# Loading the x tiles once, as bf16, on GpSimd's DMA queue in a recurrent-layer and mixture-of-experts kernel

## The chip, the cores and the metric

The kernel runs on all eight cores of one Trainium2 chip. Every core runs the same program on its own two of the sixteen batch rows (2 x 2048 tokens), and no core waits for another. The time is that of the slowest core, in microseconds on the device.

## What is computed

For each token the layer normalises x, runs a selective-state recurrence over time on the normalised values, runs a feed-forward layer with one shared and seven routed experts on the same values, and adds the product of the two, gated, to x.

```python
# H = 1024, N = 16 states, I = 2816, 7 routed experts, top 2, T = 2048
xn = layernorm(x)
dt = softplus(xn @ W_dt.T + b_dt)
state_t = exp(dt_t * A) * state_{t-1} + dt_t * B * xn_t
s_t = (state_t * C).sum(-1) + D * xn_t
ffn = shared(xn) + sum_e w[:, e] * expert_e(xn)     # w: top 2 of the softmax of xn @ wr.T
expert(h) = (silu(h @ g.T) * (h @ u.T)) @ d.T
out = x + s * silu(ffn)
```

The expert weights are zero for all but the two chosen experts, but the kernel computes all eight experts for every token.

## The kernel before

The 4096 tokens of a core are cut into four units of 1024 tokens (UNITS = 4, units 0 to 3), each into eight tiles of 128 tokens (NT = 8). A unit goes through these stages:

- Layer norm, first part (`ln_steps_a`, lines 294 to 330), eight steps a tile: load the tile of x into `xt[i % 2]` (f32, two buffers), sum it on ScalarE (line 303), sum the squared deviations on ScalarE (line 310), and make the scale and bias in five small operations that end in `stats`. For unit 0 it runs at the very start. For the units 1 to 3 its steps are put into the list `pending` when the unit before reaches expert 5, ahead of that expert's recurrence.
- Layer norm, second part, and router (`ln_steps_b`, `router_steps`), at the start of a unit: load the same tile of x again into `xt[i % 2]`, normalise it to bf16 on ScalarE (line 341), transpose it on TensorE (line 348), copy it out into `xnT` (line 355), and work out the router's weights (lines 372 to 419, with an exponential on ScalarE, line 392). Tiles go in pairs, the second one two steps behind the first.
- `dt_slab`, eight times (TensorE line 433, ScalarE lines 441 and 445).
- Eight experts (`ffn_expert`). An expert has two halves of 11 blocks of 128 columns. For each block and each of two chunks of 512 tokens, TensorE makes `ps_gate` (8 matmuls, line 664) and `ps_up` (8 matmuls, line 675), ScalarE takes the tanh of the gate (line 684), and VectorE makes `act` of them (lines 689 and 696). There are two `ps_gate` and two `ps_up` buffers. Then two down passes (`hh` 0 and 1) of eight token tiles each (line 749), summed into `acc` by VectorE (line 722).
- After every block and chunk, and after every token tile of a down pass, `drain(1)` runs one step of `pending`. There are 22 of these in a half's blocks and 16 in its down passes, 38 in a half. The recurrence (lines 477 to 508) and the layer norm of the next unit are threaded between the matmuls in this way.

Each engine runs its instructions in program order, and so do the two that issue DMAs here: SyncE (SP) and GpSimd (POOL). A DMA instruction waits on its issuing engine until its buffer is free and its source is ready; what stands behind it in the program waits too. `p.sd_queue` hands out three semaphore streams on SP, `p.gd_queue` six on POOL; a DMA also waits for the last one on its own stream.

POOL issues all weight loads. Blocks of `wgu` have three buffers; the load made when block s starts is that of block s + 2, into the buffer that TensorE has just left. The down weights `wd` have five buffers. In unit 0 the weights come from f32 tensors and are cast on the way, and SP writes each one back to DRAM as bf16 (`wgu_bf`, `d_bf`) as soon as it has landed:

```python
                if u_i == 0:
                    dma(p.gd_queue, wgu[seq % NWB][:], wgu_hbm[e_i][...], [], [("wgu", seq % NWB)])
                    dma(p.sd_queue, wgu_bf[e_i][...], wgu[seq % NWB][:],
                        [("wgu", seq % NWB)], [("gbf", e_i, b)])
```

In the units 1 to 3 POOL loads the bf16 copies and SP issues nothing but the loads of x. Before all this, SP issues one copy of the whole of x to the output in DRAM, and POOL eight loads of constants. At the end, and during the next unit's `dt_slab`, `d_tile_calc` adds the gated product to the output by accumulating DMAs.

Of the kernel before, what the change touches and what calls it, by code (L numbers as in the profile page):

```python
# [7 lines left out]
F32 = mybir.dt.float32  # L8
BF16 = mybir.dt.bfloat16
AF = mybir.ActivationFunctionType  # L10
# [145 lines left out]
def build_nc(cfg: Cfg):  # L156
# [23 lines left out]
    for e in range(E):  # L180
# [10 lines left out]
    act = sb("act", [128, cfg.IH, UT], BF16)  # L191
# [2 lines left out]
    dtbf = sb("dtbf", [128, G, UT], BF16)  # L194
    wdtT = sb("wdtT_sb", [128, G, H], BF16)
    du = [sb(f"du{i}", [128, UT], F32) for i in range(2)]
    abuf = [sb(f"abuf{i}", [128, CH], F32) for i in range(3)]
    bbuf = [sb(f"bbuf{i}", [128, CH], F32) for i in range(2)]
    sbuf_s = [sb(f"sbuf{i}", [128, CH], F32) for i in range(2)]
    ysl = [sb(f"ysl{i}", [128, UT], F32) for i in range(2)]  # L200
# [5 lines left out]
    NWD = 5  # L206
    wd = [sb(f"wd{i}", [128, WDB, 512 if H >= 1024 else H], BF16)
          for i in range(NWD)]
    xt = [sb(f"xt{i}", [128, H], F32) for i in range(2)]
    xns = [sb(f"xns{i}", [128, H], BF16) for i in range(2)]  # L210
    stats = sb("stats", [128, 64], F32)
    rt = sb("rt", [128, 4 * (E - 1)], F32)
    rsc = sb("rsc", [128, 16], F32)
# [29 lines left out]
    def dma(stream_pick, dst_ap, src_ap, reads, writes, slow=False):  # L243
        q = stream_pick()
        if slow:
            p.op(q, reads, writes,
                 (lambda e, d=dst_ap, s=src_ap: e.dma_start(
                     out=d, in_=s, allow_slow_non_contiguous=True)))
        else:
            p.op(q, reads, writes,  # L250
                 (lambda e, d=dst_ap, s=src_ap: e.dma_start(out=d, in_=s)))  # L251
# [41 lines left out]

    def ln_steps_a(u, i, xrow0):
        bi = i % 2
        kx = ("xt", bi)
        kst = ("st", i)
        so = 8 * i
        st = []
        st.append(lambda: dma(p.sd_queue, xt[bi][:],  # L300
                              x_hbm[xrow0:xrow0 + 128, :], [], [kx]))
        st.append(lambda: p.op("act", [kx], [("xns", bi), kst],
             lambda e: e.activation(
                 out=xns[bi][:], in_=xt[bi][:], func=AF.Identity,
                 accum_out=stats[:, so + 0:so + 1])))
        st.append(lambda: p.op("act", [kst], [kst],
             lambda e: e.mul(stats[:, so + 1:so + 2],
                             stats[:, so + 0:so + 1], -1.0 / H)))
        st.append(lambda: p.op("act", [kx, kst], [("xns", bi), kst],
             lambda e: e.activation(  # L310
                 out=xns[bi][:], in_=xt[bi][:], func=AF.Square,
                 bias=stats[:, so + 1:so + 2],
                 accum_out=stats[:, so + 2:so + 3])))
        st.append(lambda: p.op("dve", [kst], [kst],
             lambda e: e.tensor_scalar(
                 out=stats[:, so + 3:so + 4], in0=stats[:, so + 2:so + 3],
                 scalar1=1.0 / H, scalar2=1e-5, op0=ALU.mult, op1=ALU.add)))
        st.append(lambda: p.op("act", [kst], [kst],
             lambda e: e.activation(
                 out=stats[:, so + 4:so + 5], in_=stats[:, so + 3:so + 4],  # L320
                 func=AF.Ln)))
        st.append(lambda: p.op("act", [kst], [kst],
             lambda e: e.activation(
                 out=stats[:, so + 5:so + 6], in_=stats[:, so + 4:so + 5],
                 func=AF.Exp, scale=-0.5)))
        st.append(lambda: p.op("dve", [kst], [kst],
             lambda e: e.tensor_tensor(
                 out=stats[:, so + 6:so + 7], in0=stats[:, so + 1:so + 2],
                 in1=stats[:, so + 5:so + 6], op=ALU.mult)))
        return st  # L330

    def ln_steps_b(u, i, xrow0):
        bi = i % 2
        kx = ("xt", bi)
        kst = ("st", i)
        so = 8 * i
        st = []
        st.append(lambda: dma(p.sd_queue, xt[bi][:],
                              x_hbm[xrow0:xrow0 + 128, :], [], [kx]))
        st.append(lambda: p.op("act", [kx, kst], [("xns", bi)],  # L340
             lambda e: e.activation(  # L341
                 out=xns[bi][:], in_=xt[bi][:], func=AF.Identity,
                 scale=stats[:, so + 5:so + 6], bias=stats[:, so + 6:so + 7])))

        def tr(e):
            last = None
            for j in range(G):
                last = e.transpose(ps_mbf[:, 128 * j:128 * (j + 1)],  # L348
                                   xns[bi][:, 128 * j:128 * (j + 1)],
                                   ident_bf[:])  # L350
            return last
        st.append(lambda: p.op("pe", [("xns", bi), K_CONST + ("idb",)],
                               [("ps_mbf",)], tr))
        st.append(lambda: p.op("dve", [("ps_mbf",)], [("xnT", i)],
             lambda e: e.tensor_copy(
                 out=xnT[:, :, 128 * i:128 * (i + 1)],
                 in_=ps_mbf[:, 0:128 * G].rearrange("p (g c) -> p g c", g=G))))
        return st
# [65 lines left out]
    def dt_slab(u, g):  # L424
        for c in range(NCH):
            xnT_keys = [("xnT", i) for i in range(NT)
                        if CH * c <= 128 * i < CH * (c + 1)]
            pk = ("ps_dn", c % 2)

            def mm(e, g=g, c=c, pk=pk):  # L430
                last = None
                for kk in range(G):
                    last = e.matmul(ps_dn[c % 2][:, 0:CH],  # L433
                                    wdtT[:, kk, 128 * g:128 * (g + 1)],
                                    xnT[:, kk, CH * c:CH * (c + 1)],
                                    start=(kk == 0), stop=(kk == G - 1))
                return last
            p.op("pe", xnT_keys + [("wdtT",)], [pk], mm)
            ka = ("a", (2 * g + c) % 3)
            p.op("act", [pk, K_CONST + ("bdt",)], [ka],  # L440
                 lambda e, g=g, c=c, ka=ka: e.activation(
                     out=abuf[ka[1]][:], in_=ps_dn[c % 2][:, 0:CH], func=AF.Exp,
                     bias=bdt_sb[:, g:g + 1]))
            p.op("act", [ka, K_CONST + ("ones",)], [("dtbf", g, c)],
                 lambda e, g=g, c=c, ka=ka: e.activation(
                     out=dtbf[:, g, CH * c:CH * (c + 1)], in_=abuf[ka[1]][:],
                     func=AF.Ln, bias=ones_col[:]))

    def scan_slab_thunks(u, g, first_unit_of_batch):
# [21 lines left out]
        thunks.append(t_init)  # L471

        def t_iter(n, c):
            ia = (n * NCH + c) % 3
            ka = ("a", ia)
            p.op("act", [("dtbf", g, c), K_CONST + ("A",)], [ka],
                 lambda e, g=g, c=c, n=n, ia=ia: e.activation(  # L477
                     out=abuf[ia][:], in_=dtbf[:, g, CH * c:CH * (c + 1)],
                     func=AF.Exp, scale=a_neg[:, g, n:n + 1]))
            ib2 = (n * NCH + c) % 2  # L480
            kb = ("b", ib2)
            p.op("act", [kdu, K_CONST + ("cb",)], [kb],
                 lambda e, ib2=ib2, g=g, n=n, c=c, gb=gb: e.activation(  # L483
                     out=bbuf[ib2][:], in_=du[gb][:, CH * c:CH * (c + 1)],
                     func=AF.Copy, scale=cb[:, g, n:n + 1]))
            isb = (n * NCH + c) % 2
            ks = ("s", isb)
            if c == 0:
                init_ap = carry[:, g, n:n + 1]
                init_key = ("carry", g)  # L490
            else:
                prev = (n * NCH + c - 1) % 2
                init_ap = sbuf_s[prev][:, CH - 1:CH]
                init_key = ("s", prev)
            p.op("dve", [ka, kb, init_key], [ks],
                 lambda e, ia=ia, ib2=ib2, isb=isb, init_ap=init_ap:
                 e.tensor_tensor_scan(  # L497
                     out=sbuf_s[isb][:], data0=abuf[ia][:],
                     data1=bbuf[ib2][:],
                     initial=init_ap, op0=ALU.mult, op1=ALU.add))  # L500
            p.op("dve", [ks, kysl], [kysl],
                 lambda e, isb=isb, c=c, gb=gb: e.tensor_tensor(  # L502
                     out=ysl[gb][:, CH * c:CH * (c + 1)],
                     in0=ysl[gb][:, CH * c:CH * (c + 1)],
                     in1=sbuf_s[isb][:], op=ALU.add))
            if c == NCH - 1:
                p.op("dve", [ks], [("carry", g)],
                     lambda e, isb=isb, g=g, n=n: e.tensor_copy(  # L508
                         out=carry[:, g, n:n + 1],
                         in_=sbuf_s[isb][:, CH - 1:CH]))  # L510
# [462 lines left out]
```

How the kernel before makes its waits and increments, by code:

```python
        def run(eng, body):  # L123
            for waits, emit, stream, inc in body_ops[body]:
                for s2, v2 in waits:
                    eng.wait_ge(sems[s2], v2)
                inst = emit(eng)
                if inst is not None:
                    inst.then_inc(sems[stream], inc)
            if body == "sync":
                for s2, v2 in final_stores:
                    eng.wait_ge(sems[s2], v2)
```

## Time and profile before

| | before |
|---|---|
| runs shown | 8136.4 and 9216.38 us, median 8676.39 us |
| the profiled execution's own time | 8137.65 us |
| its span (slowest core, core 5) | 8136.1 us |
| spans of the eight cores | 8109.7 to 8136.1 us |
| TensorE matmul busy | 7586.8 us (93%) |
| VectorE busy | 4777.1 us (59%) |
| ScalarE busy | 2533.8 us (31%) |
| GpSimd busy | 635.2 us (8%) |
| loads of x | 64 of 512 KB, all on SP |

The span runs from the first to the last instruction of the slowest core. Unit 0 lasts until 2156 us, and the units 1 to 3 about 1976 us each. A row of a timeline gives the start of an instruction (or of a run of equal ones) in us from the span's start, how long it took, engine and source line, operation, out <- in, and in brackets how long its engine had sat idle before it and what released it. `PE` is TensorE, `DVE` VectorE, `ACT` ScalarE, `POOL` GpSimd, `SPq` the DMA queue of SyncE.

### The profile page before, as it was taken

To read this page: it belongs to the slowest core of one execution; us is meant where nothing else is said; L and a number is where in the kernel's file an instruction comes from. 1 tells how busy PE (TensorE), PEld (TensorE's weight loads), DVE (VectorE), ACT (ScalarE), POOL (GpSimd) and SP (SyncE) were. 2 spreads that over 40 slices of the span, in tenths; PEclk is the share of its full clock that TensorE was granted. 3 is DMA by queue.
4 is the path that set the end of the run, shared out by engine and by line. 5 is a ranking of instruction groups with operands and counts; after the bars stand their busy time and mean duration, and the time that the engine had idled before them with its cause. 6 is when DMAs were issued, how large, how long until landed. Compare 5 with 4: busy or idle time off the path is not lost.

```text
span 8136.1 us, 104554 instructions; the slowest of 8 cores (8109.7 to 8136.1 us)
## 1 busy us (share of the span) xinstructions
PE 7586.8 (93%) x35136; PEld 3424.0 (42%) x35136; DVE 4777.1 (59%) x7090; ACT 2533.8 (31%) x4087; POOL 635.2 (8%) x1170
## 2 busy tenths in 40 slices
PE   1999999899899999999989999999997999999996
PEld 0444444344344444444434444444443444444443
DVE  1666554387466655448655666636756555666654
ACT  2433222243333322234342233323325222333321
POOL 0000000000010000000010000000001000000001
PEclk9999999999899999999989999999998999999998
DMA  8566766566522222222232222222223222222222
GB/s 165 125 147 142 161 147 146 136 142 145 117 82 75 73 79 74 76 94 75 70 85 73 76 74 73 71 92 83 73 76 74 76 74 74 76 71 76 69 84 58
DMA packets 209398, 768.26 MB, mean 94 GB/s; under 512 B 24128, under 2 KB 24128, under 8 KB 208496
## 3 DMA queue, kind: packets, MB, share of 16 engines
q0 software_dynamic: 160224, 572.82, 28.2%
q1 hardware_dynamic: 48656, 188.77, 6.9%
q8 instruction: 297, 4.87, 0.2%
q14 instruction: 221, 1.81, 0.1%
HBM read 746.82 MB, written 171.97 MB: 113 GB/s over the span
## 4 chain that ended last, share of the span: by engine, by line
PE 82%; DVE 8%; issue 5%; DMA 3%; another core or an unknown queue 1%; ACT 1%; DVEq 0%; POOL 0%; ACTq 0%; POOLq 0%; SPq 0%
PE ps_up L675 29%; PE ps_gate L664 29%; PE ps_up L749 12%; PE ps_dn L749 10%; DVE sbuf L497 4%; DVE acc L722 2%; DMA out<-sbuf 1%; DMA xt<-x 1%; PE ps_dn L433 0%; DMA wgub<-wgu 0%; DVE sbuf L786 0%; DVE carry L508 0%; DVE ysl L502 0%; DVEq L126 0%
## 5 line engine op out<-in xcount | busy, mean ns | idle before, releaser
L664 PE MATMUL ps_gate<-xnT,wgub 128*128 128x512 bf16 x11264 | 2672.7, 380 | 45.9 <-DVE tsb L689 45.7
L675 PE MATMUL ps_up<-xnT,wgub 128*128 128x512 bf16 x11264 | 2672.0, 380 | 16.2 <-DVE acc L722 16.2
L684 ACT ACTIVATE tsb<-ps_gate 128x512 f32<-128x512 f32 x1408 | 840.4, 597 | 4273.4 <-PE ps_gate L664 4271.3
L689 DVE SCALAR_TENSOR_TENSOR tsb<-tsb,ps_gate 128x512 f32<-128x512 f32 x1408 | 962.1, 683 | 1348.0 <-ACT tsb L684 1214.5
L664 PEld LDWEIGHTS ps_gate<-xnT,wgub 128*128 128x128 bf16 x11264 | 1103.5, 98 | 1384.6 <-issue 68.5
L675 PEld LDWEIGHTS ps_up<-xnT,wgub 128*128 128x128 bf16 x11264 | 1104.7, 98 | 1355.7 <-issue 34.9
L749 PE MATMUL ps_up<-wd,act 128*128 128x512 bf16 x5632 | 1316.5, 379 | 145.7 <-DVE acc L722 123.6
L749 PE MATMUL ps_dn<-wd,act 128*128 128x512 bf16 x5632 | 1313.1, 379 | 3.2 <-DVE acc L710 0.6
L696 DVE SCALAR_TENSOR_TENSOR act<-tsb,ps_up 128x512 bf16<-128x512 f32 x1408 | 968.1, 688 | 375.6 <-PE ps_up L675 264.4
L483 ACT ACTIVATE bbuf<-du,cb 128x512 f32<-128x512 f32 x1024 | 731.1, 714 | 615.8 <-DVE sbuf L497 583.1
L722 DVE SCALAR_TENSOR_TENSOR acc<-ps_dn,wtok,acc 128x512 f32<-128x512 f32 x448 | 324.9, 746 | 997.3 <-PE ps_dn L749 997.3
L749 PEld LDWEIGHTS ps_up<-wd,act 128*128 128x128 bf16 x5632 | 538.5, 98 | 854.6 <-issue 233.9
L749 PEld LDWEIGHTS ps_dn<-wd,act 128*128 128x128 bf16 x5632 | 546.4, 98 | 671.5 <-issue 33.9
L502 DVE TENSOR_TENSOR ysl<-ysl,sbuf 128x512 f32<-128x512 f32 x1024 | 709.1, 692 | 110.6 <-DVE sbuf L497 5.0
L477 ACT ACTIVATE abuf<-dtbf,a_neg 128x512 f32<-128x512 bf16 x1024 | 727.8, 711 | 0.0
L497 DVE TENSOR_TENSOR_SCAN sbuf<-abuf,carry,bbuf 128x512 f32<-128x512 f32 x512 | 653.5, 1276 | 1.8 <-ACT bbuf L483 1.8
L497 DVE TENSOR_TENSOR_SCAN sbuf<-abuf,sbuf,bbuf 128x512 f32<-128x512 f32 x512 | 653.9, 1277 | 0.0
L251 POOL DMA_DIRECT2D wgub<-wgubf x528 | 279.7, 530 | 3319.9 <-PE ps_up L675 3231.8
L722 DVE SCALAR_TENSOR_TENSOR acc<-ps_up,wtok,acc 128x512 f32<-128x512 f32 x448 | 321.6, 742 | 0.5 <-issue 0.5
L251 POOL DMA_DIRECT2D wd<-dbf x288 | 153.2, 543 | 1832.4 <-PE ps_up L749 1743.9
L348 PE MATMUL ps_mbf<-ident_bf,xns 128*128 128x128 bf16 x256 | 30.7, 295 | 192.2 <-ACT xns L341 192.2
L251 POOL DMA_DIRECT2D wgub<-wgu x176 | 92.9, 528 | 1233.7 <-PE ps_up L675 1216.8
(74 smaller groups left out, 1313.2 us busy)
## 6 DMA issues: line engine op xcount, KB each, us to landing
wgub<-wgubf POOLq DMA_DIRECT2D x528, 512.0 KB, 3.5
wd<-dbf POOLq DMA_DIRECT2D x192, 512.0 KB, 4.8
wgub<-wgu POOLq DMA_DIRECT2D x176, 512.0 KB, 7.1
wgubf<-wgub SPq DMA_DIRECT2D x176, 512.0 KB, 5.5
wd<-dbf POOLq DMA_DIRECT2D x96, 384.0 KB, 4.8
xt<-x SPq DMA_DIRECT2D x64, 512.0 KB, 4.2
wd<-dT POOLq DMA_DIRECT2D x64, 512.0 KB, 9.3
dbf<-wd SPq DMA_DIRECT2D x64, 512.0 KB, 6.6
```

The lines of the kernel that those rows point to most:

```text
L251: (lambda e, d=dst_ap, s=src_ap: e.dma_start(out=d, in_=s)))
L477: lambda e, g=g, c=c, n=n, ia=ia: e.activation(out=abuf[ia][:], in_=dtbf[:, g, CH * c:CH * (c + 1)], func=AF.Exp, scale=a_neg[:, g, n:n + 1]))
L483: lambda e, ib2=ib2, g=g, n=n, c=c, gb=gb: e.activation(out=bbuf[ib2][:], in_=du[gb][:, CH * c:CH * (c + 1)], func=AF.Copy, scale=cb[:, g, ...
L497: e.tensor_tensor_scan(out=sbuf_s[isb][:], data0=abuf[ia][:], data1=bbuf[ib2][:], initial=init_ap, op0=ALU.mult, op1=ALU.add))
L502: lambda e, isb=isb, c=c, gb=gb: e.tensor_tensor(out=ysl[gb][:, CH * c:CH * (c + 1)], in0=ysl[gb][:, CH * c:CH * (c + 1)], in1=sbuf_s[isb] ...
L664: last = e.matmul(GROT[ri][:], wgu[seq % NWB][:, kk, 0:128], xnT[:, kk, CH * c:CH * (c + 1)], start=(kk == 0), stop=(kk == G - 1))
L675: last = e.matmul(UROT[ri][:], wgu[seq % NWB][:, kk, 128:256], xnT[:, kk, CH * c:CH * (c + 1)], start=(kk == 0), stop=(kk == G - 1))
L684: lambda e, it=it, c=c, ri=ri: e.activation(out=tsb[(it * NCH + c) % 2][:], in_=GROT[ri][:], func=AF.Tanh, scale=0.5))
L689: lambda e, it=it, c=c, ri=ri: e.scalar_tensor_tensor(out=tsb[(it * NCH + c) % 2][:], in0=tsb[(it * NCH + c) % 2][:], scalar=1.0, in1=GROT ...
L696: e.scalar_tensor_tensor(out=act[:, lt, CH * c:CH * (c + 1)], in0=tsb[(it * NCH + c) % 2][:], scalar=0.5, in1=UROT[ri][:], op0=ALU.mult, o ...
L722: e.scalar_tensor_tensor(out=acc[:, tg, HH * hh:HH * (hh + 1)], in0=DROT[di][:, 0:HH], scalar=wtok[:, tg, e_idx - 1:e_idx], in1=acc[:, tg, ...
L749: last = e.matmul(DROT[di][:, 0:HH], act[:, kt_g - it0, 128 * tg:128 * (tg + 1)], wd[(nblk_hh * hh + bidx) % NWD][:, kk, 0:HH], start=(kt_ ...
```

## The change

- The two f32 buffers `xt` go, and one bf16 buffer `xb16` comes that holds all eight tiles of a unit (16 KB a partition in place of 8 KB).
- The load of x in `ln_steps_a` goes to POOL's queue, and the DMA casts f32 to bf16.
- The load of x in `ln_steps_b` goes; the normalisation reads `xb16`, which still holds the tile.
- The three ScalarE passes over x read bf16 in place of f32.
- The number of `abuf` buffers gets a name, NAB, and stays 3.

```diff
-    abuf = [sb(f"abuf{i}", [128, CH], F32) for i in range(3)]
+    NAB = 3
+    abuf = [sb(f"abuf{i}", [128, CH], F32) for i in range(NAB)]
...
-    xt = [sb(f"xt{i}", [128, H], F32) for i in range(2)]
     xns = [sb(f"xns{i}", [128, H], BF16) for i in range(2)]
+    xb16 = sb("xb16", [128, NT, H], BF16)
...
     def ln_steps_a(u, i, xrow0):
         bi = i % 2
-        kx = ("xt", bi)
+        kx = ("xb16", i)
...
-        st.append(lambda: dma(p.sd_queue, xt[bi][:],
+        st.append(lambda: dma(p.gd_queue, xb16[:, i, :],
                               x_hbm[xrow0:xrow0 + 128, :], [], [kx]))
...
-                 out=xns[bi][:], in_=xt[bi][:], func=AF.Identity,
+                 out=xns[bi][:], in_=xb16[:, i, :], func=AF.Identity,
...
-                 out=xns[bi][:], in_=xt[bi][:], func=AF.Square,
+                 out=xns[bi][:], in_=xb16[:, i, :], func=AF.Square,
...
     def ln_steps_b(u, i, xrow0):
         bi = i % 2
-        kx = ("xt", bi)
...
-        st.append(lambda: dma(p.sd_queue, xt[bi][:],
-                              x_hbm[xrow0:xrow0 + 128, :], [], [kx]))
-        st.append(lambda: p.op("act", [kx, kst], [("xns", bi)],
+        st.append(lambda: p.op("act", [("xb16", i), kst], [("xns", bi)],
              lambda e: e.activation(
-                 out=xns[bi][:], in_=xt[bi][:], func=AF.Identity,
+                 out=xns[bi][:], in_=xb16[:, i, :], func=AF.Identity,
```

## Rows read from the trace of the kernel before

**Rows 1.** The chain that ended last: shares of the span by engine (profile page).

```profile
PE 82%; DVE 8%; issue 5%; DMA 3%; another core or an unknown queue 1%; ACT 1%; DVEq 0%; POOL 0%; ACTq 0%; POOLq 0%; SPq 0%
```

**Rows 2.** Spans and mean granted TensorE clock of the fastest and slowest core.

```profile
core 1: 8109.7 us, clock 0.986
core 5: 8136.1 us, clock 0.985
```

**Rows 3.** Waits, core 5, 1300 to 1720: us in total, times, longest us.

```profile
PE ps_gate L664 <- DVE tsb L689: 29.4, 4, 11.4
```

**Rows 4.** TensorE timeline, core 5: expert 5's start, unit's end, in units 0, 1.

```profile
1396.15 1.89 PE L664 MATMUL ps_gate<-xnT,wgub 128*128 128x512 bf16 x8
...
2156.12 0.60 PE L519 MATMUL ps_m<-ident_f,ysl 128*128 128x128 f32 x4
...
3422.81 1.89 PE L664 MATMUL ps_gate<-xnT,wgub 128*128 128x512 bf16 x8
...
4131.90 0.60 PE L519 MATMUL ps_m<-ident_f,ysl 128*128 128x128 f32 x4
```

**Rows 5.** TensorE timeline, core 1: expert 5's start and the end of unit 0.

```profile
1396.55 1.89 PE L664 MATMUL ps_gate<-xnT,wgub 128*128 128x512 bf16 x8
...
2130.79 0.60 PE L519 MATMUL ps_m<-ident_f,ysl 128*128 128x128 f32 x4
```

**Rows 6.** Timelines by engine, core 5, unit 0, expert 5: around one load of x.

```profile
1465.77 1.89 PE L664 MATMUL ps_gate<-xnT,wgub 128*128 128x512 bf16 x8
...
1466.54 0.53 POOL L251 DMA_DIRECT2D wgub<-wgu  x1 [6.38 <-PE ps_up L675]
...
1473.84 0.38 SPq L251 DMA_DIRECT2D xt<-x  x1
...
1482.28 1.06 ACT L303 ACTIVATE xns<-xt 128x1024 bf16<-128x1024 f32 x1 [10.47 <-DMA xt<-x]
...
1484.85 3.50 PE L664 MATMUL ps_gate<-xnT,wgub 128*128 128x512 bf16 x8 [5.10 <-DVE tsb L689]
```

**Rows 7.** POOL's timeline; DMA issues (KB each, us to landing) in unit 0, expert 5.

```profile
1396.92 1.58 POOL L251 DMA_DIRECT2D wd<-dT  x3 [21.97 <-PE ps_up L749]
...
wd<-dT POOLq DMA_DIRECT2D x1, 384.0 KB, 10.2
...
wgub<-wgu POOLq DMA_DIRECT2D x22, 512.0 KB, 7.2
...
wgub<-wgu POOLq DMA_DIRECT2D x1, 512.0 KB, 11.2
```

**Rows 8.** DMA issues, 3400 to 3640 and 3423 to 3426 (unit 1, expert 5).

```profile
wgub<-wgubf POOLq DMA_DIRECT2D x22, 512.0 KB, 3.6
...
wd<-dbf POOLq DMA_DIRECT2D x1, 384.0 KB, 5.3
```

**Rows 9.** Timeline of POOL and ScalarE, core 5, the first 180 us.

```profile
108.45 0.53 POOL L251 DMA_DIRECT2D wd<-dT  x1 [13.90 <-DMA cb<-bmat]
...
122.95 1.06 ACT L303 ACTIVATE xns<-xt 128x1024 bf16<-128x1024 f32 x1 [28.00 <-DMA xt<-x]
...
157.53 1.04 ACT L303 ACTIVATE xns<-xt 128x1024 bf16<-128x1024 f32 x1
...
161.05 1.23 ACT L341 ACTIVATE xns<-xt,stats 128x1024 bf16<-128x1024 f32 x1
...
169.90 2.36 ACT L341 ACTIVATE xns<-xt,stats 128x1024 bf16<-128x1024 f32 x2
...
177.97 2.36 ACT L341 ACTIVATE xns<-xt,stats 128x1024 bf16<-128x1024 f32 x2
```

**Rows 10.** ScalarE's timeline at the start of unit 1: the second pair's normalisations.

```profile
2164.64 2.36 ACT L341 ACTIVATE xns<-xt,stats 128x1024 bf16<-128x1024 f32 x2
```

**Rows 11.** Two groups of the profile page's list: busy us, mean ns | idle before.

```profile
L483 ACT ACTIVATE bbuf<-du,cb 128x512 f32<-128x512 f32 x1024 | 731.1, 714 | 615.8 <-DVE sbuf L497 583.1
...
L477 ACT ACTIVATE abuf<-dtbf,a_neg 128x512 f32<-128x512 bf16 x1024 | 727.8, 711 | 0.0
```

More of the change, by code:

```diff
@@ L438, in dt_slab @@
             p.op("pe", xnT_keys + [("wdtT",)], [pk], mm)
-            ka = ("a", (2 * g + c) % 3)
+            ka = ("a", (2 * g + c) % NAB)
             p.op("act", [pk, K_CONST + ("bdt",)], [ka],
@@ L473, in t_iter @@
         def t_iter(n, c):
-            ia = (n * NCH + c) % 3
+            ia = (n * NCH + c) % NAB
             ka = ("a", ia)
```

## The prediction

> **What bounds the kernel now.** I read the chain that ended last first: 82% of it is TensorE and 3% is DMA [rows 1], so only what makes TensorE wait counts, and a load matters only where a wait for it reaches TensorE. Second, the waits by place. TensorE does not wait for x directly. But in expert 5 of unit 0 it waits four times, 29.4 us in all, for VectorE's gate step [rows 3]; unit 1 has no such wait there. To size the whole of it I compared the same work in two units: from expert 5's first matmul to the unit's end core 5 takes 2156.12 - 1396.15 = 759.97 us in unit 0 and 4131.90 - 3422.81 = 709.09 us in unit 1 [rows 4]. The excess of 50.9 us holds the four waits, two like them in the down passes, and six slow restarts after them (eight matmuls take 3.50 us where they took 1.89 [rows 6]). In core 1 the stretch takes 2130.79 - 1396.55 = 734.24 us [rows 5], an excess of 25.2. Take each core's excess off its span [rows 2] and they are level: 8136.1 - 50.9 = 8085.2 and 8109.7 - 25.2 = 8084.5. So the cores differ by this stage and by little else.
>
> Third, one such wait step by step [rows 6]. TensorE starts block 8 at 1465.77; call it T. POOL then issues the weight load of block 10 at T+0.8. In SP's program the write-back of that same weight stands ahead of the load of x, so SP can't issue x before the weight has landed: x goes out at T+8.1 and ScalarE has it at 1482.28, T+16.5. ScalarE's tanh stands behind the sum over x in its program, VectorE's gate step behind the tanh, and TensorE, out of `ps_gate` buffers, stops for 5.10 us. Had x landed by 1482.28 - 5.10 = 1477.18, that is T+11.4, TensorE would not have stopped. All my estimates of this stage go by that limit.
>
> **The change, part by part.**
>
> *The load moves from SP to POOL.* In POOL's program x stands behind the weight load that goes out at T+0.8, which takes 0.53 us to issue [rows 6], so x goes out at about T+1.3, 6.8 us earlier than now. Nothing else keeps it there: the readers of that tile of `xb16` were done at the start of the unit, and the DMA six before, on the same stream, has landed. What is late next? x now stands in the DMA queue of the f32 weights, so I count from their landing. A weight load takes 7.2 us in the middle and 11.2 in the worst row [rows 7]. For what x adds I use the burst of three `wd` loads: 2.75 MB of f32, first issued at 1396.92, the third at 1396.92 + 2 x 0.53 = 1397.98 and landed 10.2 later, 11.3 us in all [rows 7]; 0.5 MB of x then takes 2.1 us. So x lands at T + 0.8 + 7.2 + 2.1 = T+10.1, 1.3 us within the limit, and in the worst row at T+14.1, 2.7 beyond it.
>
> Eight tiles with eight steps each put x's loads at blocks 0, 4 and 8 of expert 5's first half, two into its down passes, and at blocks 1, 5 and 9 of the second half, each after a block's first chunk, as in the row. Block 0 is special: x stands behind the burst itself, which lands at 1408.2, so x lands at about 1410.3 = T+14.1 with T = 1396.15. That is 2.7 us late, and with a restart of 3.50 - 1.89 = 1.6 it costs 4.3. Of the other five I take one as late as the worst row, another 4.3, since the slowest of eight cores sets the time. The two in the down passes go out early in their pass, and I leave nothing for them. Remaining excess 8.6, bounds 0 (none late) and 6 x 4.3 = 25.8 (all late). **Gain 50.9 - 8.6 = 42.3 us.**
>
> *The units 1 and 2* run the same steps for their next unit. There SP is free today and x comes early. Afterwards x goes out at T+1.3 behind a bf16 weight that takes 3.6 us [rows 8], landing at about T+0.8+3.6+2.1 = T+6.5; behind the three `wd` loads of block 0, whose last takes 5.3, at about T + 0.7 + 1.1 + 5.3 + 2.1 = T+9.2. Both are within T+11.4: ScalarE waits a little, TensorE does not. Cost 0, covered by the second `ps_gate` buffer; were that cover gone, each of the 12 loads in blocks would cost its lateness plus 1.6.
>
> *POOL's extra issues* are 32 of 0.53 us, 17 us in 8136, in stretches where POOL waits for TensorE (6.38 us before the weight load shown [rows 6]): 0. A weight load pushed back by 0.53 us has slack: landing at T+0.8+7.2 = T+8 it is wanted only two blocks after T.
>
> *The start.* Unit 0's first part begins when x lands at 122.95 and its eight tiles end at 161.05, 38.10 us [rows 9]. With x at hand a tile takes 161.05 - 157.53 = 3.52 us, so eight take 28.2: the two `xt` buffers cost 9.9 us. With eight buffers the loads run ahead. In the second part the first pair takes 169.90 - 161.05 = 8.85 and the next 8.07, so 0.8 us hang on its reload. **Gain 10.7 us.** Against it: POOL's x stands behind the constants. POOL is free at 108.45, when `cb` has landed after a wait of 13.90 [rows 9]; the next constant, at that pace, lands at 122.4, and x, 2.1 behind it in the queue, at 124.4, a loss of 1.5. If x isn't held by the queue it lands at best 3.6 us after 108.45, a gain of some 11 more. The nearest row is today's own landing, so I keep 122.95. The first weights now stand behind eight loads of x, 8 x 2.1 = 17 us from 108.45 on; the first block wants them only after the whole second part, which begins at 161.05 today: 0.
>
> *The reload in the second part* at the starts of units 1 to 3 goes. There the pair of normalisations already runs back to back, 2.36 us for two [rows 10], so no load is waited for: 0, although half the reads of x disappear.
>
> *bf16 in place of f32 into ScalarE.* A pass of 512 columns takes 711 ns from bf16 and 714 from f32 [rows 11]: 0.
>
> **Sum.** 42.3 + 10.7 = 53.0 us. From the profiled execution's 8137.65 us (span 8136.1 and 1.6 around it) this leaves 8084.7, forecast **8085 us**. Of the two runs shown, 8136.4 and 9216.38, the profiled one agrees with the lower; the median, 8676.39, lies between and no execution is near it. My number is for an execution like the profiled one.
>
> **A page beside these rows.** The Trainium skill, "DMA: Bandwidth & Descriptors", section "Anatomy of one DMA — SWDGE (gpsimd) path", gives 2.0 us plus bytes over 436 GB/s for a DMA from GpSimd; by it, as an estimate, weight and x together (1.6 MB) need 5.6 us and the block-0 burst with x (3.4 MB) 9.8, both within the limit. The rows show 7.2 for the weight alone and 11.3 for the burst without x, and I go by them. The same page, section "Queues, rings and completion order", speaks against the change: an engine consumes a ring in order but takes turns between rings packet by packet, so x in the weights' ring waits for all of their bytes, where in SP's ring it took turns.
>
> **Rivals.**
> - *No load late.* If memory gives x its 0.5 MB as fast as in unit 1 (a whole 0.5 MB load takes 3.6 us), every x of unit 0 makes its limit and all 50.9 go: 8137.65 - 50.9 - 10.7 = 8076 us. For it: SP no longer sends writes in step with x. Against: the 10.2 us of the burst.
> - *All late.* The wait changes its place: x waits behind the weights in their queue in place of SP's program. Every x of the blocks lands at T+14.1, 25.8 us stay, and the time is 8137.65 - 25.1 - 10.7 = 8102 us. For it: the 11.2 us row; against: the middle is 7.2. That is the ring-order rule above, taken at its strongest.
> - *The change does nothing for the stall.* If the gate waits in unit 0 come from the write-backs slowing memory and not from SP's order, only the start's 10.7 stays: 8127 us. Against it: x waits 7.3 us of the 16.5 for its issue alone [rows 6], and the weight loads before it never stop TensorE.
> - *Slower.* In units 1 and 2 x can no longer come early. If its 12 block loads there missed T+11.4, each would cost its lateness plus 1.6. To undo 53 us each must cost 4.4, so land at T+14.2, 13 us after issue where the rows say 3.6 to 5.3; at T+16.5, as in unit 0 today, they cost 12 x 6.7 = 80 and the time is 8165 us. A loss of 2% (163 us) would need 18 us each. It decides at T+14.2.
>
> **How the numbers follow.** Chances: forecast 0.52, none late 0.22, all late 0.14, nothing for the stall 0.05, slower than before 0.04, something else 0.03. The forecast's own range, with the start's bounds and one late load more or less, is 8073 to 8096. The range for 8 in 10 takes in the none-late and all-late cases and some of the spread between executions: 8062 to 8112. All cases but a rest lie within 2% (8137.65 less 163 is 7975), which is about what a measurement of this kernel can tell from no change: faster 0.02, same 0.95, slower 0.03.
>
> **What would show it.** In the profile after: the stretch from expert 5's start to the unit's end should take about 718 us in unit 0 (709 if none is late, 735 if all are) and 709 in units 1 and 2; the loads of x on POOL, 32 of them, in unit 0 about a microsecond behind a weight load; at most two waits of TensorE for the gate step in unit 0's expert 5, the first at block 0; no gap between the tiles of the first part, so that it ends near 151. I am wrong if the unit 1 stretch grows, if x lands later than T+11.4 at most blocks, or if the first x comes long after 123.

## The result and the profile after

| | before | changed |
|---|---|---|
| executions compared | 8135.2 to 8136.4 us | 8092.2 to 8095.3 us |
| median of all executions | 8644.2 us (12) | 8887.58 us (14) |
| ratio of the executions compared | | 0.9948, 95% interval 0.993 to 0.9966 |

In 9 of the 12 executions of the kernel before and in 9 of the 14 of the changed one the cores of one die or of both show a lower mean granted TensorE clock, down to 0.81, and these executions, the changed kernel's first profile among them, are left out of every comparison below. The changed kernel is 43 us, 0.5%, faster. My 8085 (a ratio of 0.9935) has the direction and most of the size; it is some 7 us too low, and the median of all executions, 8887.58, lies outside my range.

The rows that follow are from a second profile of the changed kernel (time 8092.34 us, core 7 the slowest). Its line numbers are lower by up to two behind the edit and higher by one ahead of it. First the cores' spans and granted clocks.

```profile
core 2: 8070.6 us, clock 0.988
core 7: 8090.8 us, clock 0.986
```

TensorE's waits from 1300 to 1720 in core 7, us in total, times, longest:

```profile
PE ps_gate L662 <- DVE tsb L687: 10.3, 2, 6.4
```

TensorE's timeline in core 7, expert 5's start and the unit's end in unit 0 and in unit 1. With the two fences above it answers to [rows 2 to 4].

```profile
1387.38 1.89 PE L662 MATMUL ps_gate<-xnT,wgub 128*128 128x512 bf16 x8
...
2110.15 0.60 PE L517 MATMUL ps_m<-ident_f,ysl 128*128 128x128 f32 x4
...
3377.22 1.89 PE L662 MATMUL ps_gate<-xnT,wgub 128*128 128x512 bf16 x8
...
4086.06 0.60 PE L517 MATMUL ps_m<-ident_f,ysl 128*128 128x128 f32 x4
```

Four waits of 29.4 us for the gate step have become two of 10.3. Unit 0's stretch takes 2110.15 - 1387.38 = 722.8 us in place of 760.0, unit 1's 4086.06 - 3377.22 = 708.8 in place of 709.1. From core 5 of before to core 7 of after the gain is 37.2 us in that stretch, 1396.15 - 1387.38 = 8.8 ahead of it, and -0.7 in the rest: 45.3, the difference of the spans.

Second, the load of x that [rows 6] showed, and the two that still stop TensorE, those of the first and sixth tile. Timelines of TensorE, POOL and ScalarE, core 7.

```profile
1450.95 1.89 PE L662 MATMUL ps_gate<-xnT,wgub 128*128 128x512 bf16 x8
...
1451.72 0.53 POOL L252 DMA_DIRECT2D wgub<-wgu  x1 [6.38 <-PE ps_up L673]
1452.23 0.54 POOL L252 DMA_DIRECT2D xb<-x  x1
...
1461.04 1.06 ACT L304 ACTIVATE xns<-xb 128x1024 bf16<-128x1024 bf16 x1 [4.05 <-DMA xb<-x]
...
1388.15 1.59 POOL L252 DMA_DIRECT2D wd<-dT  x3 [21.98 <-PE ps_up L747]
1389.70 0.56 POOL L252 DMA_DIRECT2D xb<-x  x1
...
1405.20 1.06 ACT L304 ACTIVATE xns<-xb 128x1024 bf16<-128x1024 bf16 x1 [11.78 <-DMA xb<-x]
...
1510.42 1.59 POOL L252 DMA_DIRECT2D wd<-dT  x3 [21.44 <-PE ps_up L747]
1517.27 0.53 POOL L252 DMA_DIRECT2D wgub<-wgu  x1 [5.25 <-PE ps_up L673]
1517.79 0.54 POOL L252 DMA_DIRECT2D xb<-x  x1
...
1531.74 1.06 ACT L304 ACTIVATE xns<-xb 128x1024 bf16<-128x1024 bf16 x1 [9.14 <-DMA xb<-x]
```

At block 8, T = 1450.95, x goes out at T+1.3 and is there at T+10.1, where it was T+8.1 and T+16.5 before; TensorE doesn't stop. The first tile's x, issued behind the burst of three `wd` loads, is there at 1405.20 - 1387.38 = T+17.8. The sixth tile's x goes out in block 1 of the second half, 7.4 us behind such a burst, and is there 1531.74 - 1517.79 = 14.0 us after its issue.

Third, the start, answering to [rows 9].

```profile
109.06 0.53 POOL L252 DMA_DIRECT2D xb<-x  x1 [12.79 <-DMA cb<-bmat]
121.33 3.17 POOL L252 DMA_DIRECT2D xb<-x  x6 [11.74 <-DMA dv<-dvec]
...
122.27 1.06 ACT L304 ACTIVATE xns<-xb 128x1024 bf16<-128x1024 bf16 x1 [25.60 <-DMA xb<-x]
...
151.60 2.36 ACT L339 ACTIVATE xns<-xb,stats 128x1024 bf16<-128x1024 bf16 x2
160.14 2.36 ACT L339 ACTIVATE xns<-xb,stats 128x1024 bf16<-128x1024 bf16 x2
168.21 2.36 ACT L339 ACTIVATE xns<-xb,stats 128x1024 bf16<-128x1024 bf16 x2
```

The first x is there at 122.27, as before; the eight tiles take 29.3 us in place of 38.1, and the second part begins at 151.6 in place of 161.05.

### The profile page after: what moved, and what is told of

It is laid out like the page before. It is cut to its first block, busy times and chain, and to the rows that moved or that the text cites. A ratio compares the mean times of both kernels' runs of the same rounds, so it can differ in the third digit from the quotient of the medians.

```text
span 8823.1 us, 104430 instructions; the slowest of 8 cores (8788.1 to 8823.1 us)
## 1 busy us (share of the span) xinstructions
PE 8391.8 (95%) x35136; PEld 3621.9 (41%) x35136; DVE 4828.6 (55%) x7090; ACT 2535.6 (29%) x4087; POOL 652.4 (7%) x1202
## 4 chain that ended last, share of the span: by engine, by line
PE 86%; DVE 7%; issue 4%; DMA 1%; another core or an unknown queue 1%; ACT 1%; DVEq 0%; POOL 0%; POOLq 0%; ACTq 0%
PE ps_up L673 30%; PE ps_gate L662 30%; PE ps_up L747 12%; PE ps_dn L747 11%; DVE sbuf L495 4%; DVE acc L720 1%; DMA out<-sbuf 1%; PE ps_dn L431 1%; DVE sbuf L784 0%; PE ps_m L517 0%; DVE carry L506 0%; DMA xb<-x 0%; DVE ysl L500 0%; DVE acc L708 0%
## 5 line engine op out<-in xcount | busy, mean ns | idle before, releaser
L662 PE MATMUL ps_gate<-xnT,wgub 128*128 128x512 bf16 x11264 | 2950.5, 410 | 15.1 <-DVE tsb L687 15.1
L673 PE MATMUL ps_up<-xnT,wgub 128*128 128x512 bf16 x11264 | 2947.2, 409 | 13.0 <-DVE acc L720 13.0
L662 PEld LDWEIGHTS ps_gate<-xnT,wgub 128*128 128x128 bf16 x11264 | 1167.6, 104 | 1559.3 <-issue 927.6
L673 PEld LDWEIGHTS ps_up<-xnT,wgub 128*128 128x128 bf16 x11264 | 1166.7, 104 | 1557.0 <-issue 924.0
L747 PE MATMUL ps_up<-wd,act 128*128 128x512 bf16 x5632 | 1450.6, 408 | 78.7 <-DVE acc L720 72.4
L747 PE MATMUL ps_dn<-wd,act 128*128 128x512 bf16 x5632 | 1446.4, 409 | 1.6 <-DVE acc L720 0.4
L747 PEld LDWEIGHTS ps_up<-wd,act 128*128 128x128 bf16 x5632 | 570.6, 103 | 879.9 <-issue 576.6
L747 PEld LDWEIGHTS ps_dn<-wd,act 128*128 128x128 bf16 x5632 | 580.7, 103 | 764.0 <-issue 454.5
## 6 DMA issues: line engine op xcount, KB each, us to landing
wd<-dT POOLq DMA_DIRECT2D x64, 512.0 KB, 10.3
```

The costliest lines, as they stand in the source:

```text
L662: last = e.matmul(GROT[ri][:], wgu[seq % NWB][:, kk, 0:128], xnT[:, kk, CH * c:CH * (c + 1)], start=(kk == 0), stop=(kk == G - 1))
L673: last = e.matmul(UROT[ri][:], wgu[seq % NWB][:, kk, 128:256], xnT[:, kk, CH * c:CH * (c + 1)], start=(kk == 0), stop=(kk == G - 1))
L747: last = e.matmul(DROT[di][:, 0:HH], act[:, kt_g - it0, 128 * tg:128 * (tg + 1)], wd[(nblk_hh * hh + bidx) % NWD][:, kk, 0:HH], start=(kt_ ...
```

## The experiments

Times are those of the lowest execution; the kernel before stood at 8134.4 and 8128.1 in the first two groups of runs, the changed kernel at 8092.3. There is no interval for the repeat, for the reload and for the last three kernels. The last three ran on other chips than the rest, with no time of the kernel before or of the changed one beside them that can be compared; what they gain is taken from their traces as well.

**The changed kernel once more.** No edit. 

> The changed kernel as it is, looked at once more for a profile at full TensorE clock. Theory (the load of x was late because SP's program held it behind the write-back of a weight; on POOL it goes out about 1.3 us after a block's start): in unit 0, expert 5, x is issued within 2 us of the block's start, the stretch from expert 5's first matmul to the unit's end takes 712 to 725 us in place of 760 (core 5) and 734 (core 1), with the remaining waits for the gate step at the loads that land more than 11.4 us after the start. The slowest core keeps some 8 to 16 us more than the clean 709. Rival (the stall is memory traffic and not order): the stretch stays above 735 and x lands later than 12 us at most blocks. The start: the second part of the layer norm begins near 151 in place of 161.

Measured: 8092.34 us, the rows above. The stretch takes 714.5 us in core 2 (two waits, 3.1 and 0.9) and 722.8 in core 7 (6.4 and 3.9), inside the first theory's 712 to 725. At the blocks of core 7 x is issued within 2.4 us of the block's start, where I had said 2, and the second part of the layer norm begins at 151.6.

**Only the queue moves.**

```diff
     def ln_steps_a(u, i, xrow0):      # kernel before
-        st.append(lambda: dma(p.sd_queue, xt[bi][:],
+        st.append(lambda: dma(p.gd_queue, xt[bi][:],
```

> The kernel before with one edit: the load of x in the first part goes to POOL's queue; still f32, still two xt buffers, still loaded a second time by SP. Theory (SP's order is the cause in unit 0): unit 0's stretch from expert 5 on shrinks as in the changed kernel, by 35 to 45 us in core 5, while the start keeps its 10 us of gaps between tiles because there are still two buffers; the time is 8095 to 8106 us. Rival (what counts is the bf16 tile kept on chip, or the halved reads of x): the stretch stays near 760 and the time stays at 8135.

Measured: 8105.1 us, ratio 0.9958 (0.9934 to 0.9982). Expert 5 of unit 0 begins at 1395.5 to 1398.8 as before, and the stretch from there takes 715 to 726 us. So the queue alone brings the whole of the gain in unit 0, with f32 tiles, two buffers and all 64 loads. Of the 12.8 us to the changed kernel some 11 to 12 lie ahead of expert 5, which the changed kernel, with its eight buffers, begins at 1383.0 to 1387.4.

**Only the order on SP.**

```diff
                                        # kernel before
-                for i in range(NT):
-                    pending.extend(ln_steps_a(u + 1, i, (u + 1) * UT + 128 * i))
+                la = [ln_steps_a(u + 1, i, (u + 1) * UT + 128 * i) for i in range(NT)]
+                pending.extend([la[0][0], la[1][0]])
+                for i in range(NT):
+                    pending.extend(la[i][1:4])
+                    if i + 2 < NT:
+                        pending.append(la[i + 2][0])
+                    pending.extend(la[i][4:])
```

> The kernel before with one edit: in the list of pending steps the first two loads of x are put in front and the load of tile i+2 right behind the second pass over tile i, some 12 steps earlier than now. All loads stay on SP, f32, with two buffers and a second load. Theory (order, not the queue and not memory traffic, makes x late): SP issues x one to two blocks before it is wanted, the waits for the gate step in unit 0's expert 5 go but for the first tile's, the stretch there falls from 760 to 709 to 718 us, and the time is 8085 to 8095 us; the start is as before. Rival (SP's queue itself, write-backs against loads, makes x late wherever it stands): at least half of the 50 us stays, 8110 us or more.

Measured: 8102.8 us, ratio 0.9954 (0.9931 to 0.9977). The stretch takes 718 us in core 5 and 722 in core 3, and one wait for the gate step of the eight tiles is left, the first tile's, 11.35 us in core 3. Timeline of SP and ScalarE, core 3:

```profile
1406.35 7.14 SPq L251 DMA_DIRECT2D dbf<-wd  x3
1416.46 3.08 SPq L251 DMA_DIRECT2D xt<-x  x2
...
1424.26 1.06 ACT L303 ACTIVATE xns<-xt 128x1024 bf16<-128x1024 f32 x1 [16.71 <-DMA xt<-x]
```

With T = 1398.06 the first two loads still go out at T+18.4, behind the write-backs of the burst. The other six stand behind write-backs too, but early enough, and stop nothing. So neither POOL nor bf16 nor fewer reads was needed for this part: a load that waits behind a write-back must only stand far enough ahead of its use. The time is 8 us above what I expected; half of that is the stretch, 722 where I had said 718 at most, and the rest I can't place.

**Loads a whole expert early, with steps of their own.**

```diff
+            if e_idx == min(4, E - 1) and u + 1 < UNITS:      # changed kernel
+                for i in range(NT):
+                    pending.append(ln_steps_a(u + 1, i, (u + 1) * UT + 128 * i)[0])
             if e_idx == min(5, E - 1) and u + 1 < UNITS:
...
-                                              (u + 1) * UT + 128 * i))
+                                              (u + 1) * UT + 128 * i)[1:])
```

> The changed kernel with one edit: the eight loads of the next unit's x are issued as the first eight pending steps of expert 4, a whole expert before they are wanted (the eight tiles of xb16 are free by then). Theory (what the changed kernel still loses in unit 0 is x landing late behind the f32 weights in POOL's queue): no wait for the gate step is left in unit 0's expert 5, all cores take 709 to 711 us from there, the cores' spans lie within 5 us of each other, and the time is 8074 to 8082 us. Rival (the rest of the loss is not x's landing): the time stays at 8092 and the spans keep two groups 13 us apart.

Measured: 8114.0 us, slower than the changed kernel by 22; against the kernel before the ratio is 0.9997 (0.9939 to 1.0054). Both theories missed it. The waits for the gate step did go: from expert 5's start unit 0 takes 713.8 us in core 5. But expert 4 got longer, and so did units 1 and 2, by 9 and 10 us. The waits of TensorE in unit 0's expert 4 (1130 to 1380, core 5), us in total, times, longest:

```profile
PE ps_up L747 <- DVE acc L720: 4.8, 6, 0.8
PE ps_gate L662 <- DMA wgub<-wgu: 3.9, 4, 1.9
PE ps_up L673 <- DVE acc L720: 2.7, 1, 2.7
```

The changed kernel has only the first of these there. So in unit 0 weights came late behind eight loads of x in a row; in units 1 and 2 core 5 has no such wait. My reading of the rest is that the eight steps pushed the recurrence back until it met the down pass. Of the 9 us in unit 1 the waits for the accumulator hold 6.3; what is left of them I haven't traced.

**The same loads, without steps of their own.**

```diff
+                if e_idx == 4 and u + 1 < UNITS:      # changed kernel
+                    for i in range(NT):
+                        ld = ln_steps_a(u + 1, i, (u + 1) * UT + 128 * i)[0]
+                        it_th[1 + 4 * i] = (lambda ld=ld, th=it_th[1 + 4 * i]: (ld(), th()))
                 pending.extend(it_th)
...
+                    pending.append(None)              # where the load stood
-                    pending.extend(ln_steps_a(u + 1, i, (u + 1) * UT + 128 * i))
+                    pending.extend(ln_steps_a(u + 1, i, (u + 1) * UT + 128 * i)[1:])
```

> The changed kernel with the loads of x one expert early again, but without taking steps of their own: each of the eight is issued together with every fourth recurrence step of expert 4, and an empty step stands where the load stood, so that every other step keeps its place in the order. Theory A (what the changed kernel still loses in unit 0's expert 5 is x landing behind the f32 down-weight bursts): no wait for the gate step is left there, all cores take 709 to 712 us from expert 5's start to the unit's end (714 to 723 in the changed kernel), and the time is 8078 to 8084 us in place of 8092. It also says that the loss of the first early-load variant came from the eight steps it put ahead of the recurrence, and not from loading early. Theory B (loading early is itself harmful, by holding the weights up): the time is 8100 or more again, with waits for weights and for the accumulator in expert 4.

Measured: 8080.1 us, ratio to before 0.9936 (0.9907 to 0.9965), as theory A has it. Core 5, expert 5's start and the unit's end:

```profile
1384.06 1.89 PE L662 MATMUL ps_gate<-xnT,wgub 128*128 128x512 bf16 x8
...
2093.01 0.60 PE L517 MATMUL ps_m<-ident_f,ysl 128*128 128x128 f32 x4
```

708.95 us: the excess is gone to within a microsecond, with no wait for the gate step between 1300 and 1720 in any core. That settles what the changed kernel still lost there: x landing behind the weights in POOL's queue, 12 us in the slowest core. It also clears early loading as such of the 22 us. It does not part the eight steps from the eight loads in a row, since the loads here are also spread out; the weights that came late in the variant above are 3.9 us of it in core 5.

**Layer norm behind the recurrence.**

```diff
-            if e_idx == min(5, E - 1) and u + 1 < UNITS:      # changed kernel
-                for i in range(NT):
-                    pending.extend(ln_steps_a(u + 1, i, (u + 1) * UT + 128 * i))
...
+            if e_idx >= 5 and u + 1 < UNITS:                  # after the recurrence's steps
+                for i in range(3 * (e_idx - 5), min(3 * (e_idx - 4), NT)):
+                    pending.extend(ln_steps_a(u + 1, i, (u + 1) * UT + 128 * i))
```

> The changed kernel with the layer-norm steps of the next unit put behind the recurrence steps of the experts 5, 6 and 7 (three, three and two tiles) in place of all ahead of expert 5's. The loads stay one step ahead of their use. Theory A (a recurrence that is pushed back runs into the down passes, where VectorE's recurrence work makes TensorE wait for the accumulator, 2.7 us and some 0.8 us at a time, about 10 us for each expert so pushed): the waits of ps_up for the accumulator at the gate-up blocks (16.2 us, 6 times) go, and each of the units 0 to 2 is 10 to 20 us shorter: 8035 to 8065 us. Theory B (these waits belong to the down passes and not to the order of the list): they stay, and the time is 8085 to 8095.

Measured: 8061.5 us at the lowest; the ratio, 0.9967 (0.9925 to 1.0009), doesn't settle it. The cores 4 to 7 of the profile, at a granted clock of 0.988, take 8054.6 to 8061.4 us against 8076.9 to 8090.8 of the same cores in the changed kernel. The waits of `ps_up` for the accumulator at the gate-up blocks, 16.2 us in the changed kernel, are gone, but the small ones in the down passes grew. Core 5 over the whole span, the changed kernel's two rows and then this kernel's only one:

```profile
PE ps_up L747 <- DVE acc L720: 119.3, 156, 1.2
...
PE ps_up L673 <- DVE acc L720: 16.2, 6, 2.7
```

```profile
PE ps_up L747 <- DVE acc L720: 127.6, 168, 1.1
```

In core 5 unit 0's stretch falls from 722.9 to 704.1 us, 13.9 of which is the late loads, and units 1 and 2 fall by 4.5 and 2.5. I had expected 10 to 20 each: the order is worth 2.5 to 5 us a unit.

**The reload put back.**

```diff
     def ln_steps_b(u, i, xrow0):      # changed kernel
+        st.append(lambda: dma(p.gd_queue, xb16[:, i, :],
+                              x_hbm[xrow0:xrow0 + 128, :], [], [("xb16", i)]))
```

> The changed kernel with the second load of x put back: the second part of the layer norm loads each tile once more, on POOL, into the same xb16 tile. Theory A (the reload was hidden and dropping it gave nothing): 8090 to 8096 us, the same as the changed kernel, with the pairs of normalisations still 8.07 us apart at the starts of units 1 to 3. Theory B (halving the reads of x is part of the gain): 8100 us or more, with ScalarE waiting for x there.

Measured: 8093.1 us, cores at 8078.3 to 8091.5, where the changed kernel has 8092.3. Pairs of normalisations at unit 1's start in core 5, 8.07 us apart as before:

```profile
2121.25 2.36 ACT L341 ACTIVATE xns<-xb,stats 128x1024 bf16<-128x1024 bf16 x2
...
2129.32 2.36 ACT L341 ACTIVATE xns<-xb,stats 128x1024 bf16<-128x1024 bf16 x2
```

Half the reads of x, 32 of 64, are worth less than a microsecond.

**Three edits together.** Early loads as above, layer norm behind the recurrence, and the copy to the output in pieces (its diff stands with the next kernel). 

> The changed kernel with three edits: loads of x with every fourth recurrence step of expert 4, layer-norm steps behind the recurrence of the experts 5 to 7, and the copy of x to the output cut into 32 pieces of 512 KB, one issued on SP at each expert's start, in place of one copy of 16 MB at the very start. Theory A (the first x lands at 122 us only because the copy and the constants go first): the first x lands by 30 to 40 us, some 85 us are gained there, with 10 more from the late loads and 30 to 50 from the order of the steps: 7930 to 7985 us. Theory B (the constants and not the copy hold the start): the first x still lands after 80 us, and the time is 8010 or more.

Measured: 7981.5 us, ratio to before 0.9814 (0.9786 to 0.9843), the upper end of what I expected. The first x is there at 27.80 us in place of 122 (core 0):

```profile
21.25 0.53 POOL L252 DMA_DIRECT2D wrT_sb<-wrT  x1 [15.22 <-DMA a_neg<-alog]
...
22.44 3.18 POOL L252 DMA_DIRECT2D xb<-x  x6
...
27.80 1.06 ACT L303 ACTIVATE xns<-xb 128x1024 bf16<-128x1024 bf16 x1 [5.14 <-DMA xb<-x]
```

**The copy in pieces alone.**

```diff
-    dma(p.sd_queue, out_hbm, x_hbm, [], [("ocopy",)])      # changed kernel
...
+            r0 = u * UT + 128 * e_idx                      # at each expert's start
+            dma(p.sd_queue, out_hbm[r0:r0 + 128, :], x_hbm[r0:r0 + 128, :],
+                [], [("ocopy", u, e_idx)])
```

> The changed kernel with one edit: the 16 MB copy of x to the output is cut into 32 pieces of 512 KB, one issued on SP at the start of each expert, in place of one copy at the very start. Theory A (the copy holds the first x until 122 us in the kernel before and in the changed one alike): the first x is there at 28 us as in the version with three edits, the first matmul of expert 5 in unit 0 moves by 90 to 95 us, the rest of the kernel is as in the changed one, and the time is 7995 to 8005 us. Theory B (the pieces cost later what the copy costs at the start, by traffic beside unit 0's weights): unit 0 from expert 0 on gets longer by 15 us or more and the time is 8015 or more.

Measured: 8009.1 us, 83 less than the changed kernel and 4 above theory A. In core 1 unit 0 ends 2108.05 - 2017.41 = 90.6 us earlier. Unit 1 then takes 10.6 us longer, 8 of them in one wait of its `dt_slab`: nothing holds the 24 pieces of the units 1 to 3 back on SP, they go out together, and the accumulating stores to the output wait, and with them VectorE, ScalarE's `abuf` and TensorE. Timelines of SP, VectorE, POOL and TensorE, core 1:

```profile
2002.26 68.72 SPq L252 DMA_DIRECT2D out<-x  x24
...
2070.67 0.69 DVE L783 SCALAR_TENSOR_TENSOR sbuf<-abuf,acc 128x512 f32<-128x512 f32 x1 [8.78 <-DMA out<-sbuf]
...
2072.76 0.85 POOL L796 DMA_DIRECT2D out<-sbuf  x1 [9.36 <-DVE sbuf L790]
...
2077.57 6.50 PE L430 MATMUL ps_dn<-xnT,wdtT_sb 128*128 128x512 bf16 x16 [12.88 <-ACT abuf L438]
```

**W_dt behind x**, added to the three edits: its load moves behind the eight loads of x of unit 0. 

> The version with three edits and one more: the 2 MB load of W_dt goes behind the eight loads of unit 0's x on POOL in place of ahead of them. Theory A (what is left of the start is the W_dt load ahead of x): the first x lands at 9 to 13 us in place of 28, W_dt is there before the first dt slab wants it, and the time is 7982 less 14 to 18: 7964 to 7970 us. Theory B (the weights of expert 0, moved up with x, then wait for W_dt's 4 MB and come late): at least half of this is lost again and the time is 7972 or more.

Measured: 7965.7 us; the first x is there at 12.91 (core 7). That is theory A.

**Paced pieces**, added to that:

```diff
+                        pace = ([("pace", u, e_idx)] if hidx == 0 and bidx == 0 and c == 0 else [])
-                        p.op("act", [pg], [kt],
+                        p.op("act", [pg], [kt] + pace,
...
-                [], [("ocopy", u, e_idx)])
+                [("pace", u, e_idx - 1) if e_idx else ("pace", u - 1, E - 1)],
+                [("ocopy", u, e_idx)])
```

> The version with W_dt behind x, with one more edit: each 512 KB piece of the copy to the output waits for the first tanh of the expert before it, so that the 24 pieces of units 1 to 3 no longer go out together at the end of unit 0. Theory A (the one long wait of TensorE in unit 1's dt stage, 12.9 and 15.6 us in the two versions with pieces against 4.5 to 5.5 elsewhere, is the accumulating stores held up by these pieces): the longest such wait falls to 4 to 6 us and the time from 7965.7 to 7953 to 7958 us. Theory B (the wait belongs to the earlier start): it stays, and the time is 7963 or more.

Measured: 7957.6 us. The longest of these waits is 4.7 us in core 7 and 5.3 in any core, where the kernel without pacing has 12.2 to 19.3:

```profile
PE ps_dn L427 <- ACT abuf L435: 54.3, 29, 4.7
```

That names the cause of the wait, and this is the fastest version: 178 us, 2.2%, below the kernel before's 8135.2, measured in another group of runs.

## Why the prediction came out as it did

**What held TensorE was right, and is now shown.** I had said that unit 0's excess comes from SP's program order. The order alone on SP, and the queue alone with nothing else changed, each take most of it away; the rival that the change does nothing for the stall is out.

**The timing of a block was right.** Issue at T+1.3 and landing at T+10.1 were forecast for a load behind one weight; at block 8 both came out so, and at the three like it, blocks 4, 5 and 9, x is there at T+8.3, T+8.4 and T+9.3, all within T+11.4.

**The step of the sum that failed is the remaining excess**, "remaining excess 8.6": it was 722.8 - 709.1 = 13.7 in the slowest core. The limit of T+11.4 held: in core 7 the first tile's x came 17.8 - 11.4 = 6.4 us late and TensorE waited 6.4, the sixth tile's came 15.2 - 11.4 = 3.8 late and it waited 3.9. What I had too early is when x lands. For the first tile I put x 2.1 us behind a burst that landed 11.3 us after its start, T+14.1 and 2.7 late, and I took that burst from core 5 alone [rows 7]. DMA issues of the burst, KB each, us to landing: core 7 of before, then the cores 6 and 7 of the changed kernel:

```profile
wd<-dT POOLq DMA_DIRECT2D x1, 384.0 KB, 13.2
...
wd<-dT POOLq DMA_DIRECT2D x1, 384.0 KB, 9.8
xb<-x POOLq DMA_DIRECT2D x1, 256.0 KB, 11.8
...
wd<-dT POOLq DMA_DIRECT2D x1, 384.0 KB, 12.7
xb<-x POOLq DMA_DIRECT2D x1, 256.0 KB, 15.4
```

The burst's last load took 9.8 to 10.5 us in the cores 1, 5 and 6 of before and 11.9 to 13.5 in the five others, with no x behind it. In the changed kernel it takes 9.8 to 9.9 in the cores 0, 2, 4 and 6, and there x lands at T+14.2 to T+14.3, as forecast; in the cores 1, 3, 5 and 7 it takes 12.5 to 13.3 and x lands at T+16.8 to T+18.5. So the term was right for one half of the cores and too small for the half that sets the time. The other term is an oversight: I wrote "at blocks 1, 5 and 9 of the second half" and treated the three alike, but block 1 also follows a burst, that of the second half. Its x, at T+15.2, cost 3.9 us in core 7 and a slow restart, as at the first tile; in core 2 it cost 0.9 without one, and the excess there is 5.4.

**The page's formula.** I set the estimate from the Trainium skill, "DMA: Bandwidth & Descriptors", section "Anatomy of one DMA — SWDGE (gpsimd) path", beside the rows: 9.8 us for the burst with x. It took 1405.20 - 1388.15 = 17.1 in core 7 and 13.5 in core 6, so the measurement decides against it here. What the same page says in "Queues, rings and completion order", that an engine consumes a ring in order, fits: x was last of the four.

**The start was nearly right.** 10.7 us forecast; expert 5 begins 8.8 us earlier when the slowest cores are compared and 9.1 in core 5. The first x is there at 122.27, as I chose; the eight tiles take 29.3 us and not 28.2, since the second x is late, and the first pair 8.5 and not 8.07.

**The zeros held.** The units 1 and 2: unit 1's stretch takes 708.8 us, and the whole of unit 2 takes 1975.4 in core 7 where it took 1975.8 in core 5 of before. bf16 into ScalarE: the first pass has a median of 1056 ns where it had 1049. The reload: nothing, by its own experiment. POOL's issues: no wait of TensorE for weights above 0.2 us in any core of the changed kernel.

**The rivals.** "No load late" is what the loads without steps reach, 8080 us, against the 8076 that I gave for it. "All late" and "slower" didn't come.

**What the number stands for.** "My number is for an execution like the profiled one" is the second step that failed, and the one by which the result leaves my range: the median of all executions is 8887.58 us, outside 8062 to 8112. I had two runs, one of them at 9216.38, and took the other for granted; the executions compared, at 8092.2 to 8095.3, lie inside the range.

## What to carry to other kernels

A load that shares an in-order issuing engine with write-backs waits for whatever the write-back waits for; put it ahead in the program or on another engine, and count when it lands against when the buffers of the bounding engine run out. On the new queue look at what stands directly ahead of each single load: it was the two behind bursts, not the typical ones, that kept a quarter of the stall in the slowest core (13.7 of 760.0 - 709.1 = 50.9 us). When work is threaded into a bounding engine's gaps, a step more or less moves all that comes behind it, so an experiment must keep the places: the same eight loads cost 22 us with steps of their own, in a row, and gained 12 without, spread out. And read a load's time in all cores: the one core that I read had the fast bursts.

## What the runs showed of the hardware that I had not expected

- One DRAM-to-DRAM copy of 16 MB holds up the loads beside it. While it runs, 119.9 us in core 7, the 64 KB constants land 12 to 14 us apart and the first x at 122 us; without it the first x lands at 28 us, and ahead of the 2 MB of W_dt at 13.
- The same burst of `wd` loads takes longer in one core of each pair of neighbours (0 and 1, 2 and 3, and so on): its last load lands after 12.5 to 13.3 us in the cores 1, 3, 5 and 7 of the changed kernel and after 9.8 to 9.9 in the others. In the run with only the queue moved the slow ones are the cores 0, 2, 5 and 6, at 13.0 to 13.8 against 9.7 to 9.9. What picks them stays open.
- Stores that accumulate into DRAM were held by copies on another queue: 24 pieces together cost TensorE one wait of 12.2 to 19.7 us, depending on core and kernel, paced pieces none above 5.3.
